# Mamba block and linear attention on one core: the second image's dt chain goes ahead of the gate projections, the half-time column of dt is kept apart, and the PSUM pairs are dealt anew

## What was changed

- **PE** projects x7 at once after the second dt argument, where z1 stood; the gates z3 to z7 come after the second image's `xdbl`, and between or behind its dt arguments; the transposes 4 and 5, which stood among the first inputs of the scan, stand in the stage.
- **ACT** does `silu_conv` 5 to 7 and the softplus of the second image ahead of the gates 4 to 7, then goes back to silu. The eight `half_way` instructions go from the first decays to behind the sixth, in one block.
- **DVE** does `convolve(7)` ahead of the first image's `largest_dt`, and copies column 512 of the four dt tiles of an image to `DTMAX` after `rates` (`middle_column`, new). `half_way` reads this copy, so that `take_dxt(4)` to `take_dxt(7)` and SP's reload wait for the copy (`col_rd`) and no longer for `half_way` (`a0_rd`).
- **PSUM** pairs are dealt to the new order.

```diff
-        PAIR_USERS = ("z0 x6 V3 z2 z4 z6 V6 tr4 tr6 y0".split(),
-                      "x2 xd0 z1 tr3 rates0 z7 V7 tr5 tr7 halves0 y1".split(),
-                      "x0 x3 x5 V1 tr0 x7 z3 z5 V4 u0".split(),
-                      "x1 x4 V0 V2 tr1 tr2 xd1 V5 u1".split())
+        PAIR_USERS = ("z0 x6 V3 z1 xd1 z4 tr5 tr6 y0".split(),
+                      "x2 xd0 x7 z2 z3 V6 tr4 tr7 halves0 y1".split(),
+                      "x0 x3 x5 V1 tr0 tr2 rates0 V4 V7 z6 u0".split(),
+                      "x1 x4 V0 V2 tr1 tr3 V5 z5 z7 u1".split())
...
             for g in (2, 3):        # SP
                 sp.wait_ge(S["dx_rd"], 2 * g + 2)
-                sp.wait_ge(S["a0_rd"], 2 * g + 2)
+                sp.wait_ge(S["col_rd"], 2)
                 first_dt(g)
...
 def take_dxt(e):            # ACT
-                    act.wait_ge(S["a0_rd"], e - DT_ + 1)
+                    act.wait_ge(S["col_rd"], 1)
 def half_way(e):
+                act.wait_ge(S["col_rd"], b + 1)
-                act.activation(LATE[:, 1 + b, g, :], rates_of(b)[:, g, :], ACT.Exp, scale=dt(e)[:, HALF:HALF + 1]).then_inc(S["a0_rd"], 1)
+                act.activation(LATE[:, 1 + b, g, :], rates_of(b)[:, g, :], ACT.Exp, scale=DTMAX[:, e:e + 1]).then_inc(S["a0_rd"], 1)
...
+            def middle_column(b):      # DVE
+                dve.wait_ge(S["rate_rd"], b + 1)
+                dve.tensor_copy(DTMAX[:, DT_ * b:DT_ * b + DT_], DTS[b][:, :, HALF]).then_inc(S["col_rd"], 1)
             convolve(6)
+            convolve(7)
             for e in range(DT_):
                 largest_dt(e)
             rates(0)
-            convolve(7)
+            middle_column(0)
             for e in range(DT_, NG):
                 largest_dt(e)
             rates(1)
+            middle_column(1)
...
 # ACT's list
-            half_way(0)
             decay(0)
             decay(1)
-            half_way(1)
-            take_dxt(4)
-            for e in range(2, 6):
-                half_way(e)
-            take_dxt(5)
             decay(2)
-            half_way(6)
-            half_way(7)
+            take_dxt(6)
             decay(3)
-            take_dxt(6)
             keep_last(0)
             decay(4)
             take_dxt(7)
             decay(5)
+            for e in range(NG):
+                half_way(e)
             diagonals(1, 2)
-            diagonals(1, 3)
             keep_last(1)
             decay(6)
+            diagonals(1, 3)
             diagonals(1, 0)
             decay(7)
             diagonals(1, 1)
```

More of the change, by code:

```diff
@@ L289, in mamba_attention_kernel @@
             ln_mu_ps ln_cent ln_sq ln_var_ps ln_lnv ln_rstd ln_mul ln_aff ln_out
-            diagd_rd kept a_exp a_rd lim_inv rate_rd quad_ps quad_rd xi_ps c0_rd c1_self c1_rd xc_rd zi_ps sz_rd
+            diagd_rd kept col_rd a_exp a_rd lim_inv rate_rd quad_ps quad_rd xi_ps c0_rd c1_self c1_rd xc_rd zi_ps sz_rd
             xd_ps xd_rd bt_ps bt_rd v_ps dt_rd top_rd dx_rd dxt_ps dxt_rd a0_rd
@@ L747, in _ @@
             softplus(2)
+            first_tap(7)
+            softplus(3)
             take_dxt(0)
-            softplus(3)
             take_dxt(1)
-            first_tap(7)
             act.wait_ge(S["st_taps"], 16 * QT * 4)
@@ L755, in _ @@
             silu_conv(4)
+            silu_conv(5)
+            silu_conv(6)
             silu_gate(1)
-            silu_conv(5)
+            silu_conv(7)
+            take_dxt(2)
             silu_gate(2)
-            take_dxt(2)
+            take_rates()
+            take_dxt(3)
+            diagonals(0, 2)
+            take_xdbl(1)
             silu_gate(3)
[L761 to L769, removed]
             take_bt(1)
-            silu_gate(6)
-            silu_gate(7)
             softplus(4)
@@ L775, in _ @@
             softplus(6)
+            diagonals(0, 3)
             softplus(7)
+            silu_gate(4)
+            silu_gate(5)
+            take_dxt(4)
+            silu_gate(6)
+            take_dxt(5)
+            silu_gate(7)
             act.preload_act_table_set(LN_EXP)
@@ L1098, in _ @@
             dt_preact(1)
-            project_in("z", 1)
+            project_in("x", 7)
             dt_preact(2)
@@ L1103, in _ @@
             dx_by_time(1)
-            project_in("x", 7)
+            project_in("z", 1)
+            dx_by_time(2)
             project_in("z", 2)
-            dx_by_time(2)
-            project_in("z", 3)
             dx_by_time(3)
-            project_in("z", 4)
             xdbl(1, 0)
@@ L1112, in _ @@
             xdbl(1, 2)
-            project_in("z", 5)
             rates_by_four()
             xdbl(1, 3)
-            project_in("z", 6)
+            project_in("z", 3)
             b_by_time(1)
             dt_preact(4)
-            project_in("z", 7)
             dt_preact(5)
             dt_preact(6)
+            project_in("z", 4)
             dt_preact(7)
+            project_in("z", 5)
+            dx_by_time(4)
+            project_in("z", 6)
+            dx_by_time(5)
+            project_in("z", 7)
             def inputs(s, p):
@@ L1168, in _ @@
             inputs(0, 0)
-            dx_by_time(4)
             inputs(0, 1)
-            dx_by_time(5)
+            dx_by_time(6)
             inputs(1, 0)
-            dx_by_time(6)
+            dx_by_time(7)
             inputs(1, 1)
-            dx_by_time(7)
             for s in range(2, STEPS):
```

## The computation

```python
xz = xs @ in_proj_w.T
xin, z = jnp.split(xz, 2, axis=-1)
xc = silu(causal_conv4(xin) + conv_b)
xdbl = xc @ x_proj_w.T              # 16 columns for dt, 16 for B, 16 for C
dt = softplus(xdbl[..., :16] @ dt_proj_w.T + dt_proj_b)
A = -exp(A_log)
h = exp(dt * A) * h + (dt * xc) * B # the scan, for every channel and state
y = (h * C).sum(states) + xc * D
y = y * silu(z)
out = y @ out_proj_w.T
```

## Baseline

| | |
|---|---|
| runs | 677.47, 682.2, 685.64 us; median 682.2 |
| profiled execution | 683.73 us, of which the span from first to last instruction is 681.7 us |
| stage from the projection of z1 to the first input of the scan | 69.3 to 115.5 us |
| first scan instruction | 122.78 us |
| scan's fifth step starts | 147.82 us |
| scan's last step starts | 456.86 us |
| PE, DVE, ACT, POOL busy in the span | 92%, 77%, 56%, 53% |
| granted clock of PE, mean | 0.98 |

### Its profile

The page is one execution under the profiler, slowest core; times in us unless marked ns, Lnnn a source line. Parts: engine busy times, 40 slices in busy tenths (PEclk is TensorE's granted clock), DMA queues, the critical chain, the costliest instruction groups (busy, mean ns, idle before and its releaser), DMA issues.

```text
span 681.7 us, 26249 instructions
## 1 busy us (share of the span) xinstructions
PE 624.3 (92%) x11916; PEld 450.1 (66%) x11916; DVE 526.9 (77%) x487; ACT 384.8 (56%) x782; POOL 363.4 (53%) x132
## 2 busy tenths in 40 slices
PE   2999999789978999899999999999799699999997
PEld 1443434679977889787898888887655355555533
DVE  5795602779968999799898998896979587993465
ACT  1773666798766677677777876630147345334100
POOL 1000502489988899699898988893400035443000
PEclk9998999899999999899999999999999799999999
DMA  7990631610074110430342100005229799890203
GB/s 221 78 77 4 185 94 67 167 23 20 19 173 111 35 50 20 111 112 20 108 130 51 50 19 4 20 4 182 43 75 180 182 230 230 184 177 3 55 9 123
DMA packets 72630, 62.17 MB, mean 91 GB/s; under 512 B 34024, under 2 KB 57576, under 8 KB 72520
## 3 DMA queue, kind: packets, MB, share of 16 engines
q1 hardware_dynamic: 71560, 60.09, 39.2%
q10 hardware_dynamic: 960, 0.41, 0.2%
HBM read 44.22 MB, written 15.25 MB: 87 GB/s over the span
## 4 chain that ended last, share of the span: by engine, by line
PE 66%; DVE 6%; DMA 3%; issue 3%; ACT 2%; SPq 1%; DVEq 0%; ACTq 0%
PE PS L1140 31%; PE PS L1162 7%; PE PS L1279 7%; PE PS L1370 4%; PE PS L1385 4%; DMA patch_rows<-arena 3%; PE PS L1192 3%; DVE X L1599 2%; PE PS L1159 2%; PE PS L1258 1%; PE PS L1356 1%; SPq L483 1%; PE PS L1298 1%; PE PS L1248 1%; DVE WIN L1599 1%
## 5 line engine op out<-in xcount | busy, mean ns | idle before, releaser
L557 POOL TENSOR_TENSOR X<-X,spare 128x2048 f32<-128x2048 f32 x32 | 146.8, 4588 | 25.6 <-DVE X L1599 13.5
L1140 PE MATMUL PS<-mid,arena 128*32 128x128 f32 x4096 | 136.9, 275 | 8.5 <-issue 7.5
L1140 PE MATMUL PS<-WPR,arena 128*32 128x128 f32 x2048 | 134.9, 277 | 10.3 <-issue 3.6
L1140 PE MATMUL PS<-APROD,arena 128*32 128x128 f32 x2048 | 133.3, 278 | 2.8 <-issue 2.6
L1140 PEld LDWEIGHTS PS<-mid,arena 128*32 128x32 f32 x4096 | 121.4, 111 | 20.6 <-issue 14.4
L1140 PEld LDWEIGHTS PS<-WPR,arena 128*32 128x32 f32 x2048 | 115.5, 112 | 21.3 <-issue 15.6
L1140 PEld LDWEIGHTS PS<-APROD,arena 128*32 128x32 f32 x2048 | 113.8, 112 | 2.0 <-issue 1.5
L790 ACT ACTIVATE arena<-arena,small 128x512 f32<-128x512 f32 (+1 forms) x150 | 99.6, 714 | 21.0 <-DVE X L1599 12.1
L557 POOL TENSOR_TENSOR arena<-arena,spare 128x2048 f32<-128x2048 f32 x16 | 73.4, 4589 | 10.7 <-ACT mid L798 6.2
L582 POOL TENSOR_TENSOR arena<-arena,PWR 128x512 f32<-128x512 f32 x30 | 40.6, 1382 | 71.7 <-PE PS L1279 71.6
L557 POOL TENSOR_TENSOR WIN<-WIN,spare 128x2048 f32<-128x2048 f32 x16 | 73.4, 4589 | 6.6 <-DVE WIN L1599 4.1
(11 more groups left out here) (184 smaller groups left out, 1087.4 us busy)
## 6 DMA issues: line engine op xcount, KB each, us to landing
arena<-dt_rows SPq DMA_DIRECT2D x56, 256.0 KB, 3.8
arena<-patch_rows SPq DMA_DIRECT2D x40, 324.0 KB, 6.2
patch_rows<-arena SPq DMA_DIRECT2D x10, 648.0 KB, 7.0
X<-in_x SPq DMA_DIRECT2D x4, 1024.0 KB, 7.3
dt_rows<-arena SPq DMA_DIRECT2D x8, 512.0 KB, 4.9
spare<-c_rows SPq DMA_DIRECT2D x64, 64.0 KB, 2.1
tap_rows<-WPR SPq DMA_DIRECT2D x24, 88.0 KB, 8.1
mid<-dt_rows SPq DMA_DIRECT2D x8, 256.0 KB, 3.8
```

What stands on the lines that cost most here:

```text
L557: pool.tensor_tensor(HB[s % 4], HB[s % 4], CROW[:, k % 2:k % 2 + 1, :].broadcast_to([P, QN, HALF]), ALU.mult).then_inc(S["g_rd"], 1)
L1140: mm = pe.matmul(PS[32 * n:32 * n + 32, 4 + i, j * P:(j + 1) * P], DXT[:, DT_ * b + g, 4 * h + j, 32 * i:32 * i + 32], DIAGB[k % 2][n][:, ...
```

## Forecast, written ahead of the run

PE was taken to bound the stage, engines waiting for each other the scan's start. Gains of 2.7 (first scan) and 5.8 (start) sum to 8.5 us: 682.2 − 8.5 = 673.7, say 674 us; range 671 to 677, with partial case and spread 667 to 683.

## Measured

The edit saved 1.2% of the run time.

The changed kernel took 671.25 us (median of four runs, 670.26 to 672.91), the kernel before 680.22 beside it (677.47 to 685.64): ratio 0.9881, 95% interval 0.9845 to 0.9917, that is 8.1 us less (5.6 to 10.5). Forecast were 674 us, a range of 667 to 683, and a gain of 8.5 us. The kernel before took 2.0 us less in these runs than the 682.2 from which the forecast started, so the gain says more than the distance from 674. A later set of runs gave 671.88 beside 679.12, ratio 0.9905 (0.9874 to 0.9936).

The account below looks back on a forecast made before the run.

Parts of the forecast that it names:

- The stage: Up to the first scan: PE's work bounds it, softplus(7) ends at 104.75 for 118.15, first scan 120.1 for 122.78; 2.7 us gained.
- The start: First scan to fifth step: ACT without a pause sets it, 19.2 us for 25.04; 5.8 us gained.
- The sum: Whole kernel: 2.7 + 5.8 = 8.5 us gained, arriving at the end.
- The span from the fifth step to the last: The scan behind its start: runs evenly at 5.24 us a step and stays as before, 309 us.
- PE's standstill of 2.84 us: Scan's start: PE stands mid-input while SP reloads dt; should go when the reload comes earlier.
- three chains behind the late softplus: Before and in the scan's start: DVE's second `rates` (2.40 us), POOL's products holding the third decay, SP's reload of dt.
- the clock as an addition: Scan's start: beside the waits, PE after idling ran 125.2 to 128.2 at clock 0.50, an input taking 3.41 us for 1.75.
- The price of `middle_column`: DVE's new copy: 0.23 us taken, since POOL rests there; bounds 0.23 and 2.40, nothing on the path at either end.
- Part lost: Scan's start: ACT's waits and PE's moved standstill leave a gain of 2 to 6 us, 676 to 680 us; chance 0.25.
- Slower by the clock: Stage, 87 to 116 us: PE falls to 1.2 GHz, costing up to 29 us more; chance 0.05.

Follow-up runs that it names:

- stage_only: The changed kernel's stage order, but half_way reads dt itself and it and transposes 4 and 5 stand as before; ratio to the kernel before 0.9911 (0.9875 to 0.9946).
- rates_first: The kernel before with POOL's product 6 held back until DVE's second `rates` are done; ratio to the kernel before 0.9947 (0.9923 to 0.9970).
- column_only: The kernel before with the column kept apart and half_way in one block behind the sixth decay, stage order as before; ratio 1.0045 (1.0016 to 1.0075).
- two_more_tables: The changed kernel with two more table loads directly ahead of the first decay; ratio to the kernel before 0.9943 (0.9915 to 0.9972).

## Review

### Why the prediction was right, point by point

**The stage** came out as walked. From the mark: last softplus finished at 35.6 (forecast 104.75 − 69.35 = 35.4), last projection over at 46.8 (47.05), first scan 50.74 (50.75). The waits of PE for pairs were 0.60, about 0.1 and 0.43. stage_only shows that this order is most of the gain; which of its parts (the gates behind the second `xdbl`, `convolve(7)` early, the pairs) gives how much was not tried.

**The start**: 19.2 us forecast, 19.20 and 19.19 measured. `half_way` took 1.68 for 1.8, the diagonals were done at 136.3 − 68.55 = 67.8 (137.3 − 69.35 = 67.95). That ACT sets it is shown only in part: relieving it of 4.2 us brought 0.5 where the forecast's reasoning gave 0.9.

**The sum** of 8.5 us was 8.5 at the fifth step; the ratio gives 8.1 and, the second time, 6.5 (4.4 to 8.6). The span from the fifth step to the last, which was to stay at 309, was 305.2 and 304.2; the kernel before had 305.4 in its second trace, so its 309 was of one execution.

Three steps of the reasoning were wrong although the sum was right.
- *PE's standstill of 2.84 us "should go with it"*: it belonged to one execution and cost 1.0 us there. The second trace of the kernel before has none, a slow time longer by 2.5 us, and by that the same fifth step. So the start's 5.8 us stand in both traces, but that they do is luck: the forecast built on a start that in its other execution was slow for another reason.
- *The three chains behind the late softplus were told as if side by side, and the clock as an addition* ("beside that"). They are one chain: POOL blocks `rates`, the first scan comes late, PE idles 3.2 us, its clock falls, and by that input and transpose, and so the third decay, come late. Blocking makes `rates` 2.2 us longer. Without it the third decay came 3.0 to 4.2 us earlier (against the two traces); 2.3 were left at the fifth step behind the wait for the reload, and 3.6 in the whole. My expectation for rates_first repeated this error.
- *The price of `middle_column`*: 0.17 measured, near the 0.23 taken. The upper bound, 2.40, was right too (2.21 in column_only), but "nothing on the path at either end" holds only while the first scan doesn't hang on DVE.

**The rivals.** Part lost: no, at the fifth step. Slower by the clock: it did not come, but the mechanism is real; the experiments place it in the scan's first two steps, at most 1.3 us away, and not in the stage, where I had put it. The Trainium skill, ScalarE: Activation LUTs (What ACT_TABLE_LOAD costs), counts 2.66 us for a switch; the loads shown here take 1.28, and two more of them moved the first scan by 2.56, not 5.3.

Open: why the whole moved by 3.6 us in rates_first and the fifth step by 2.3 (the interval, 2.0 to 5.2, holds both); what stops PE in a standstill; and what, beside the stretches at the lower clock, makes the part behind the fifth step vary between executions. That 1.3 us more of idle time on PE cost the clock was seen with one and two loads, one trace each; the idle spans later in the scan show that it need not be so every time.

### What to carry to other kernels

Where several engines wait for each other at the start of a stage, walk the new order by hand, engine by engine, with the durations of the rows: here it came within 0.1 us. Then ask of each wait what it does to the engine that waits: at this place idle spans of 3.0 us and more on PE were each followed by work at 1.2 GHz, so that 1.3 us of delay cost 2.95 at the fifth step, and 2 us of useless transposes in the gap gained 2.4. And trace the kernel before twice before a wait of it is given a price: here two executions ended in the same place by different ways. A small DVE instruction is cheap only while POOL rests; place it by POOL's list as well as by DVE's own.

### What the runs showed of the hardware

- A one-input TENSOR_SCALAR of 128x4 f32, its input and output in SBUF, lasted 2.35 us beside POOL's products, a COPY of 128x4 2.21 us (0.17 with POOL at rest), while a RECIPROCAL of 128x4 just ahead of it took 0.18 and a TENSOR_REDUCE of 128x1024 its 1.15, both beside POOL's products too. The Trainium skill, SBUF — State Buffer (SBUF: two separate sides), names operations with two SBUF inputs and those in a 2-port mode. Whether these small instructions ran in such a mode no trace here shows. That tiny ones with a single input are blocked was not what I had expected of the page, and the edit built on it failed.
- PE, idle 3.2 us, ran 3.0 us at 1.2 GHz in one execution of the kernel before and 5.5 in another, at the same place of the program. Elsewhere it kept 2.4 GHz behind an idle span of 3.23 us (two_more_tables, 196.8 to 204.0) and lost it soon after one of 2.38 (changed kernel, 207.8).
